# Deformable convolution in a fused block: shared patches around base points instead of eight-row windows per tap

## The edit

The image, padded to an 18x18 grid of base points, is cut into 9 bands of 3 blocks of 2x6 base points. A patch of 4x8 pixels around each block holds all that an offset of at most 1 can reach, and it is the same for all nine taps: a tap's window moves with the tap, so the base point of a position is position + tap. A weight tile has four images x 32 patch pixels on its 128 columns, so one transpose serves four images. The patches of the source come from VectorE's 32x32 block transposes. Sampling uses diagonal 32x32 tiles of TensorE, one image each, with all nine taps in the columns. Offsets are computed with positions on partitions from the start, in four parts (group x half image). Products of all parts but none of the samples come before the branch. The sampled maps are evacuated in bands by ScalarE and VectorE, and nine full matmuls contract them.

The core of the diff (the dense form for far offsets changes too and is left out):

```diff
-                for w, r in enumerate(LOCAL_ROWS):
-                    mm = pe.transpose(bank[2 + g][:, w * P:(w + 1) * P], gn[g][:, r * W:(r + WR) * W], ident)
...
+            def sources(g):
+                dve.wait_ge(s["pad_done"], g + 1)
+                for bc in range(ACROSS):
+                    dve.transpose(src[g][:, bc::ACROSS, :], windows(g, bc)).then_inc(s["src_done"], 1)
...
+            def hats(q):
+                dve.wait_ge(s["off_done"], q + 1)
...
+                for a, n in ((0, slice(0, WIN_R)), (1, slice(WIN_R, WIN_R + WIN_C))):
+                    o = off[:, q, :, a].rearrange("p (b k) -> p b k", b=GB).unsqueeze(3)
+                    dve.tensor_tensor(d[:, :, :, n], base[:, :, :, n],
+                                      o.broadcast_to([P, GB, TAPS, n.stop - n.start]), ALU.add).then_inc(s["dist"], 1)
...
+                link(dve.scalar_tensor_tensor(out=flat, in0=flat, scalar=-1.0, in1=flat, op0=ALU.mult, op1=ALU.max))
+                dve.tensor_scalar(flat, flat, 1.0, 1.0, ALU.min, ALU.subtract).then_inc(s["hat_done"], 1)
+            def products(q):
...
+                for b in range(GB):
+                    dve.tensor_tensor(prod[q][:, :, b].rearrange("p k (r c) -> p k r c", r=WIN_R),
+                                      d[:, b, :, 0:WIN_R].unsqueeze(3).broadcast_to([P, TAPS, WIN_R, WIN_C]),
+                                      d[:, b, :, WIN_R:].unsqueeze(2).broadcast_to([P, TAPS, WIN_R, WIN_C]),
+                                      ALU.mult).then_inc(s["prod"], 1)
...
             for g in range(G):
                 group_norm(g)
+            for g in range(G):
+                sources(g)
+            for q in range(PARTS):
+                if q == PARTS - 1:
+                    largest()
+                hats(q)
+                if q == PARTS - 1:
+                    decide()
+                products(q)
             dve.wait_ge(s["near_done"], 1)
...
+            def sides(g):
+                act.copy(gn[g][:, 0, 1:H + 1, 1:W], mid[:, :, 0:W - 1]).then_inc(s["gn_side"], 1)
+                act.copy(gn[g][:, 2, 1:H + 1, 0:W - 1], mid[:, :, 1:W]).then_inc(s["gn_side"], 1)
...
+            def weights(q):
...
+                for ky in range(KS):
+                    f = q * KS + ky
+                    act.wait_ge(s["tr_bank"], f + 1)
+                    act.copy(tap_rows(g, ky)[:, :, h * P:(h + 1) * P],
+                             ring[f % RING][:, 0:KS * P].rearrange("p (k q) -> p k q", k=KS)).then_inc(s["evac"], 1)
...
+            def band(n):
+                act.wait_ge(s["band_mm"], n + 1)
+                g, br = divmod(n, BANDS)
+                act.copy(samp[g][:, :, 2 * br * BASE:2 * (br + 1) * BASE],
+                         smp_ps[n % 3][:, 0:BAND].rearrange("p (k n) -> p k n", k=TAPS)).then_inc(s["band_act"], 1)
...
+            def offsets(q):
...
+                pe.matmul(out, at["ones"][0:1, :], b_off[:], start=True, stop=False, skip_group_check=True)
...
+                        mm = pe.matmul(out, rows[:, o:o + P], w_off[:, ky * KS + kx, :], start=False,
+                                       stop=(kx == 2 and ky == KS - 1), skip_group_check=True)
...
+            def transposes(q):
...
+                    for kx in range(KS):
+                        mm = pe.transpose(ring[f % RING][:, kx * P:(kx + 1) * P],
+                                          prod[q][:, ky * KS + kx].rearrange("p b n -> p (b n)"), ident)
...
+            def sample(n):
...
+                for bc in range(ACROSS):
+                    for b in range(GB):
+                        rows = slice(b * C, (b + 1) * C)
+                        mm = pe.matmul(out[rows, :, :, 6 * bc:6 * bc + 6], src[g][rows, br * ACROSS + bc, :],
+                                       around(g, br, bc)[rows], start=True, stop=True, tile_position=(b * C, b * C),
+                                       skip_group_check=True)
...
+            def contract(mode, g):
...
+                    mm = pe.matmul(conv_ps[:, 0:T], w_k[:, k, :], u[:, ky:ky + H, kx:kx + W], start=(k == 0),
+                                   stop=(k == TAPS - 1))
...
+                    transposes(2)
+                    for n in range(BANDS):
+                        if n == 4:
+                            transposes(3)
+                        sample(n)
+                    sample(BANDS)
+                    contract(mode, 0)
+                    for n in range(BANDS + 1, BANDS + 5):
+                        sample(n)
+                center(0, 0)
+                if mode == "near":
+                    for n in range(BANDS + 5, 2 * BANDS):
+                        sample(n)
...
+                contract(mode, 1)
...
             keep_busy(5)
+            offsets(0)
+            offsets(1)
+            offsets(2)
+            transposes(0)
+            offsets(3)
             count_near()
+            transposes(1)
             pe.wait_ge(s["near_done"], 1)
```

More of the change, by code:

```diff
@@ L24 @@
 G = B // GB
[L25 to L33, removed]
+HALVES = 2
+PARTS = G * HALVES
 OC = 2 * TAPS
-HATS = {"local": 4, "dense": 2}
 RING = 3
+WIN_R, WIN_C = 4, 8
+WIN = WIN_R * WIN_C
+BASE = H + 2
+BANDS, ACROSS = BASE // 2, BASE // 6
+BLOCKS = BANDS * ACROSS
+BAND = TAPS * 2 * BASE
+ROW_PITCH = 3 * T + 13
+TAP_PITCH = T - 1
 def constants():
@@ L45, in constants @@
     t["same_image"] = (img[:, None] == img[None, :])
[L47 to L52, removed]
-    k = np.arange(TAPS)
[L54 to L59, removed]
+    row, col = p // W, p % W
+    k = np.arange(TAPS)
+    up, left = (row[:, None] + k // KS) % 2, (col[:, None] + k % KS) % 6
+    t["near_base"] = np.concatenate([up[..., None] + 1 - np.arange(WIN_R), left[..., None] + 1 - np.arange(WIN_C)], axis=2)
+    t["far_y"] = np.stack([row + h * (H // 2) for h in range(HALVES)], 1)[:, :, None, None] \
+        + (k // KS - 1)[None, None, :, None] - np.arange(H)
+    t["far_x"] = (col[:, None] + (k % KS - 1)[None])[..., None] - np.arange(W)
+    t["ones"] = np.ones((P, P))
     t["step_identity"] = (ch[:, None] == np.arange(C)[None]) * float(T * HEADS)
@@ L71, in constants @@
     return {n: np.ascontiguousarray(a.reshape(P, -1).astype(np.float32)) for n, a in t.items()}
-FIRST = ("identity", "pick_offsets")
+FIRST = ("near_base", "ones")
 def build(nc, ap):
@@ L115, in build @@
         gn_r = sb("gn_r", [P, G, 6])
[L116 to L122, removed]
-        is_far = ctx.enter_context(nc.sbuf_tensor("is_far", [1, 1], mybir.dt.int32))
[L124 to L129, removed]
+        gn = [sb(f"gn{g}", [P, KS, H + 2, W]) for g in range(G)]
+        gn_pad = [sb(f"gn_pad{g}", [P, H + 4, W + 4]) for g in range(G)]
+        src = [sb(f"src{g}", [P, BLOCKS, C]) for g in range(G)]
+        off = sb("off", [P, PARTS, GB * TAPS, 2])
+        near_max = sb("near_max", [P, 2])
+        is_far = ctx.enter_context(nc.sbuf_tensor("is_far", [1, 1], mybir.dt.int32))
+        hat = [sb(f"hat{q}", [P, GB * TAPS, WIN_R + WIN_C]) for q in range(PARTS)]
+        prod = [sb(f"prod{q}", [P, TAPS, GB, WIN]) for q in range(PARTS)]
+        wts = [sb(f"wts{g}", [P, 2600]) for g in range(G)]
+        samp = [sb(f"samp{g}", [P, TAPS, BASE * BASE]) for g in range(G)]
+        far_gn = [sb(f"far_gn{g}", [P, 2, P]) for g in range(G)]
+        far_hat = sb("far_hat", [P, GB, TAPS, H + W])
+        far_prod = sb("far_prod", [P, 2, T])
+        far_wts = sb("far_wts", [P, 2, 2, P])
         x1 = [sb(f"x1_{g}", [P, T]) for g in range(G)]
@@ L194, in build, with tap_rows, around, windows @@
         block = ctx.enter_context(nc.Block())
[L196 to L211, removed]
+        def tap_rows(g, ky):
+            return wts[g][:, ky * ROW_PITCH:ky * ROW_PITCH + KS * T].rearrange("p (k q) -> p k q", k=KS)
+        def around(g, br, bc):
+            o = 2 * br * W + 6 * bc
+            w = wts[g][:, o:o + TAPS * TAP_PITCH].rearrange("p (k n) -> p k n", k=TAPS)
+            return w[:, :, 0:2 * W].rearrange("p k (r c) -> p k r c", r=2)[:, :, :, 0:6]
+        def windows(g, bc):
+            pitch = W + 4
+            return bass.AP(gn_pad[g], 6 * bc, [[(H + 4) * pitch, P], [2 * pitch, BANDS], [pitch, WIN_R], [1, WIN_C]])
+        def on_act(n):
+            return (n - BANDS) % 2 == 1 if n >= BANDS else n < 5
+        def bands(act, n):
+            return sum(on_act(i) == act for i in range(n))
         @block.sync
@@ L306, in group_norm @@
                 link(dve.reciprocal(r[:, g, 4:5], r[:, g, 1:2]))
[L307 to L313, removed]
@@ new lines, in far_band, with far_convolve @@
+            def far_band(g, h, k, n):
+                ky, kx = divmod(k, KS)
+                dve.wait_ge(s["f_mm"], n + 1)
+                to = samp[g][:, k].rearrange("p (r c) -> p r c", r=BASE)
+                dve.tensor_copy(to[:, h * (H // 2) + ky:(h + 1) * (H // 2) + ky, kx:kx + W],
+                                smp_ps[n % 2][:, 0:P].rearrange("p (r c) -> p r c", c=W)).then_inc(s["far_samp"], 1)
+            def far_convolve():
```

(212 more changed lines are left out.)

350 lines of the change are left out of this document (90 added, 260 removed).

## The computation

```python
x = x + _L0_conv_ref(_gn(x), w_off, b_off, w_dcn)      # x: (8, 32, 16, 16)

offset = conv3x3(x, w_off) + b_off                      # 18 maps: dy, dx of 9 taps
y  = base_y + dy                                        # base_y = row + ky - 1
xc = base_x + dx
sampled = v00*(1-wy)*(1-wx) + v01*(1-wy)*wx + v10*wy*(1-wx) + v11*wy*wx
out = einsum('bckhw,ock->bohw', sampled, w_dcn)         # 9 taps, 32 -> 32 channels
```

## The kernel as it stood

| what | value |
|---|---|
| time, median of 3 runs | 108.65 us (102.69 to 108.67) |
| profiled execution: its time | 102.69 us |
| profiled execution: its span | 100.8 us |
| mean granted TensorE clock | 0.966 |
| TensorE matmul busy | 82.6 us (82%), 1616 instructions |
| TensorE weight load busy | 63.6 us (63%) |
| VectorE busy | 49.5 us (49%), 94 instructions |
| ScalarE busy | 46.2 us (46%), 100 instructions |
| GpSimd busy | 9.9 us (10%), 13 instructions |

### Its profile

The page is one execution under the profiler, slowest core; times in us unless marked ns, Lnnn a source line. Parts: engine busy times, 40 slices in busy tenths (PEclk is TensorE's granted clock), DMA queues, the critical chain, the costliest instruction groups (busy, mean ns, idle before and its releaser), DMA issues. The chain is left out here.

```text
span 100.8 us, 3546 instructions
## 1 busy us (share of the span) xinstructions
PE 82.6 (82%) x1616; PEld 63.6 (63%) x1616; DVE 49.5 (49%) x94; ACT 46.2 (46%) x100; POOL 9.9 (10%) x13
## 2 busy tenths in 40 slices
PE   5999993308999999999999998878566678479990
PEld 4856672105988878858887956656445454276970
DVE  0450297399999499469637124302010214385230
ACT  5130168103797797656585344435124123455411
POOL 6000092791000000000000000000000000000000
PEclk9999999955699999999999999999999999999999
DMA  2998000000000000000000000000000000000003
GB/s 69 283 340 241 13 0 0 13 0 7 0 0 7 0 0 7 0 0 7 0 0 0 7 7 0 7 0 7 10 0 7 7 0 7 0 0 0 7 0 104
DMA packets 2385, 2.90 MB, mean 29 GB/s; under 512 B 688, under 2 KB 1856, under 8 KB 2368
## 3 DMA queue, kind: packets, MB, share of 16 engines
q1 hardware_dynamic: 2080, 2.18, 6.9%
q10 hardware_dynamic: 288, 0.46, 1.4%
HBM read 2.38 MB, written 0.26 MB: 26 GB/s over the span
## 5 line engine op out<-in xcount | busy, mean ns | idle before, releaser
L581 ACT COPY wts<-banks 128x512 f32<-128x512 f32 x36 | 19.2, 593 | 13.6 <-PE banks L743 13.6
L348 DVE TENSOR_TENSOR hats<-hat_y,hat_x 128x1152 f32<-128x1152 f32 (+2 forms) x17 | 24.3, 1468 | 1.8 <-issue 1.6
L743 PE MATMUL banks<-table,hats 128*128 128x128 f32 x144 | 20.9, 295 | 4.2 <-issue 3.9
L743 PEld LDWEIGHTS banks<-table,hats 128*128 128x128 f32 x144 | 17.0, 151 | 6.5 <-issue 4.4
L764 PE MATMUL banks<-wts,gn_t 128*32 128x128 f32 x256 | 12.2, 281 | 0.0
L764 PEld LDWEIGHTS banks<-wts,gn_t 128*32 128x32 f32 x256 | 7.2, 108 | 2.3 <-issue 1.5
L702 PE MATMUL banks<-gn_pad,w_off 128*72 128x256 f32 x36 | 8.6, 394 | 0.0
L768 PE MATMUL banks<-wts,gn_t 128*32 128x64 f32 x64 | 8.4, 219 | 0.0
L702 PEld LDWEIGHTS banks<-gn_pad,w_off 128*72 128x72 f32 x36 | 5.3, 150 | 2.9 <-issue 0.4
L262 POOL TENSOR_TENSOR hat_y<-table,off_t 128x576 f32<-128x576 f32 (+1 forms) x3 | 6.1, 2032 | 10.1 <-DVE off_t L472 10.1
L768 PEld LDWEIGHTS banks<-wts,gn_t 128*32 128x32 f32 x64 | 7.0, 110 | 0.0
(11 more groups left out here) (118 smaller groups left out, 105.9 us busy)
## 6 DMA issues: line engine op xcount, KB each, us to landing
table<-in_table SPq DMA_DIRECT2D x1, 644.5 KB, 5.6
w<-in_w SPq DMA_DIRECT2D x2, 256.0 KB, 3.3
w_off<-in_w_off ACTq DMA_DIRECT2D x1, 324.0 KB, 3.2
x_in<-in_x SPq DMA_DIRECT2D x2, 128.0 KB, 3.1
q_t<-in_q_t SPq DMA_DIRECT2D x1, 128.0 KB, 3.5
v_t<-in_v_t SPq DMA_DIRECT2D x1, 128.0 KB, 4.7
gate_w<-in_gate_w SPq DMA_DIRECT2D x1, 128.0 KB, 3.3
out<-y SPq DMA_DIRECT2D x1, 128.0 KB, 1.7
```

The source lines that it names most:

```text
L348: dve.tensor_tensor(out[:, taps], hy[:, taps].unsqueeze(3).broadcast_to([P, n, nr, W]), hx[:, taps].unsqueeze(2).broadcast_to([P, n, nr, W ...
L581: act.copy(wts[:, n % 2, 512 * i:512 * i + 512], ring[f % RING][:]).then_inc(s["evac"], 1)
L743: mm = pe.transpose(ring[f % RING][:, (slot % 4) * P:(slot % 4 + 1) * P], hats_of(mode, u)[:, i * P:(i + 1) * P], ident)
```

## On the chip

The kernel now needs 8.1% less time.

The kernel after the change took 98.83 us (median of 12 runs, 94.17 to 107.47) against 105.31 us before (median of 12, 102.51 to 108.67). The ratio is 0.9186 (95% interval 0.9139 to 0.9233): 8% faster.

The account below looks back on a forecast made before the run. TensorE was taken to set the pace from group norm to the last sum into x1. Terms -14.4 - 1 + 4 + 3 + 2 = -6.4 us, with perhaps 4 more from overlapping, near -10: 96 us, range 90 to 103.

Parts of the forecast that it names:

- The main cause: Convolution between group norm and last sum into x1: 36 transposes instead of 144 remove 108 x 0.133 = 14.4 us from TensorE.
- TensorE's part alone: Same stretch: ScalarE's copies and VectorE's products also shrink, but neither was alone the limit, so their savings are not counted.
- The 4 us without a source: Overlapping of products and copies with waits gives back perhaps 4 us more, from -6.4 to near -10 us.
- Sampling: TensorE's sampling matmuls: 18 bands at 0.5 us, four tiles side by side, 9 us against about 10 before, -1 us.
- The contraction: TensorE's contraction of the sampled maps: 18 full matmuls of 256 columns at 0.48 us, 8.7 us, about 4 us more.
- The front: Ahead of the branch, on VectorE: block transposes, then four rounds of about 3 us each; flag some 3 us later.
- the price of the branch: From flag to TensorE's restart: the idle time behind the branch, 3.91 us before the change, stays.
- The clock: TensorE's granted clock, 0.74 on average in the idle time behind the branch, may stay low for 2 us longer.
- The strongest way to the other side: Sampling's diagonal tiles do not overlap: a band costs about 1.5 to 2 us, sampling 20 us more, time near 112 us.

Follow-up runs that it names:

- the 93.76 us run: The changed kernel as it is, run again for a second trace: 94.37 us median, 93.64 fastest of 4; the profile shown is of its 93.76 us run.

## Review

### Why the prediction was right, and which terms were off

The forecast was about 10 us less, 96 us, for reasons on TensorE's path. The measured gain is 8% (ratio 0.9186, interval 0.9139 to 0.9233), 6.5 us between the medians and 8.80 us between the spans of two traces, 100.8 and 92.0 us. Direction and main cause were right; that the total came so close is partly luck, since its terms were off by up to 3.4 us, some one way and some the other.

**The main cause.** TensorE sets the pace of the convolution behind the branch, and the change takes most of its transposes away: 144 become 36, because one transpose serves four images. The stretch from TensorE's restart to the last sum into x1 fell from 37.91 to 27.14 us. TensorE was busy for 37.41 us of it before and for 25.82 us after. With each transpose of the new kernel issued four times, so that their number is 144 again, the fastest run went from 93.64 to 103.86 us, and the gain was gone. That run does not restore the old cost in its old place: in its trace 4.6 us of the loss lie in this stretch, and most of the rest ahead of it, where half of the new kernel's transposes stand. The term itself was put at 108 x 0.133 = 14.4 us; the transposes' busy time fell from 20.9 us to 1.15 + 2.18 + 2.15 + 1.20 = 6.7 us, by 14.2 us.

**What else had to shrink with them.** The prediction counted TensorE's part alone, on the ground that copies and products were no limit by themselves. For the kernel before that is true only while the transposes are there. With three of four transposes left out of it, and products and copies kept, a cut reckoned at 13.2 us lowered the median by 7.1 us (104.72 to 97.58). Part of the difference is VectorE, which then worked without a gap for 22 us; part is that the transposes left, in twos and threes, took 10.6 us busy and not a quarter of 20.9; and the clock was lower in that trace. So the smaller and earlier products of the new kernel (VectorE's busy time behind the branch fell from 26.93 to 5.94 us) help the cut in transposes to count; how much of the gain needs them was not measured alone. Nor are the copies free: with each of the new kernel's 12 weight copies done three times, its fastest run went from 93.64 to 98.88 us.

**The 4 us without a source.** The forecast added 4 us for "the overlapping of products and copies with waits", with no row behind them. What the traces have that its other terms lack is something else: 18 of the 36 transposes that are left, 1.15 + 2.18 = 3.3 us, moved ahead of the branch, into time in which TensorE waited for VectorE or for the flag in any case.

**Sampling was mis-sized.** Forecast: a band 0.5 us, 9 us in all, 1 us less than before. Measured: 0.64 us a band at the full clock (3.82 us for six), 0.8 us for the first four (3.27 us, granted clock 0.79), and 12.5 us busy in all. Before, a unit of 1.83 us less its 1.20 us of transposes gives 0.63 us, 10.1 us for sixteen. So sampling grew by 2.4 us where a fall of 1 was forecast. That the tiles overlap, on which the forecast hung, is borne out: with the same matmuls issued image by image, a band took 1.07 us and the fastest run 103.95 us instead of 93.64, as much lost as with the transposes issued four times.

**The contraction** was forecast at 8.7 us, 4 us more than before. It took 8.3 us against 4.2 + 1.4 = 5.6 us, 2.7 us more.

**The front** was forecast 3 us later. The flag came at 21.16 instead of 17.56 us, 3.60 us later, and the price of the branch stayed: 4.84 us from flag to TensorE's first work, 4.94 before. The cause is in VectorE's timeline: block transposes, then three parts of hats and products at 3.25 us each, without a gap, ahead of the search for the largest offset, and the hats of the fourth part ahead of the decision, which could have been taken 1.3 us earlier by the end of the count that it needs (19.70 us). With the search and the decision one part earlier the kernel took 96.72 us at best, not better; its one trace had TensorE at half pace in the offsets. There too TensorE restarted 4.75 us behind the flag, and not at a fixed distance from the end of the products, so the restart goes with the flag.

**The clock** was forecast to cost 2 us more. In the traces compared it is the same behind the branch: a mean of 0.94 of full in both kernels, with nine transposes in 2.15 us instead of 1.20 at the start of the new one. Ahead of that it is lower after the change (0.94 instead of 1.00 in the front, 0.50 instead of 0.75 from the flag to the restart), with no wait that follows from it. In other runs a cost of the forecast's size does occur: in the other trace of the new kernel, of a run of 103.15 us, the third and fourth offset parts took 3.91 and 4.12 us instead of 2.23, and TensorE restarted at 28.46 us, 2.5 us later.

**A gain that no term had.** The attention stretch, in which the two kernels do the same work, fell from 25.38 to 23.80 us. TensorE's matmuls there waited for nothing the profile shows for 2.2 + 1.4 + 0.5 = 4.1 us before and 1.1 + 1.1 + 0.3 = 2.5 us after, which is the 1.6 us. Why these gaps are shorter was not tried, and they differ between runs of the same attention code: with the new kernel's transposes issued four times, the stretch took 24.51 us, also at the full clock. A difference of 0.7 us thus arises with no change to that stage, and how much of the 1.6 us belongs to the change is open.

**The sum with measured terms.** Behind the branch the transposes fell by 20.9 - 3.4 = 17.5 us (half of those left stand ahead of it now); with +2.4 for sampling and +2.7 for the contraction that makes -12.4. Groups overlap, so TensorE's busy time fell by 37.41 - 25.82 = 11.6 us, and its idle time rose from 0.50 to 1.32 us, which gives the -10.8 of the stretch. Then -10.8 + 3.6 - 0.1 - 1.6 = -8.9 us, within rounding of 8.80. The strongest way to the other side, tiles that do not overlap and a time near 112 us, did not come about; the run with less overlap, 103.95 us at best, shows that the danger was real.

### What to carry to other kernels

Before cutting the work of the engine that sets the pace, read how full the next engine is in the same stretch: here a cut reckoned at 13 us brought 7, and VectorE worked without a gap for 22 us of that run. Work moved ahead of a branch is only free while the flag does not stand behind it in some engine's order. When small matmuls are packed into diagonal tiles as here, issue them so that the tile changes each time; the order alone was worth 10 us of 94.

### What the runs showed of the hardware that was not expected

The granted clock fell while TensorE was busy without a gap. With the transposes issued four times, windows of the front show TensorE busy for 3.70 of 3.70 us and 3.87 of 3.87 us at clocks of 0.57 and 0.50:

```profile
8.50:12.20 3.70, 3.70 (x21) 3.52 (x19) 3.60 (x11) 0.00 (x1) 0.00 (x0) 0.57 0.43 150
12.83:16.70 3.87, 3.87 (x19) 3.87 (x19) 2.96 (x8) 0.00 (x0) 0.00 (x0) 0.50 0.00 0
```

It had been busy since 3.39 us, with the same offset matmuls that ran at the full clock in the trace of the 93.76 us run. The fourfold transposes come later and are not the cause: in the trace of the unchanged new kernel's 103.15 us run the clock was 0.54 from 10.70 to 14.40 us, with TensorE busy throughout. The Trainium skill, page "TensorE: Matmul & The Clock Gate", section "What's actually happening", describes the lower level as the default that activity releases. The traces show a fall that this does not account for: the engine was busy all through it.

The record of the clock can also be at odds with the durations. In the kernel with the earlier flag, 18 offset records took 4.12 us, as at half clock elsewhere, in windows whose granted clock is given as 1.00 (a run of the new kernel with a mean recorded clock of 0.983 took 103.16 us, one with 0.945 took 94.17):

```profile
10.96:15.00 4.04, 4.04 (x19) 3.91 (x18) 2.96 (x8) 0.00 (x0) 0.00 (x0) 1.00 0.00 0
```

And with sampling image by image the clock stayed at 0.50 for the first ten bands, although TensorE was busy in all of that window too. After the change it rose within the first four (0.79 over them). One trace, of a run of 114.2 us, does not show that the order is the cause:

```profile
36.56:46.20 9.64, 9.64 (x145) 9.08 (x144) 1.98 (x4) 0.91 (x2) 0.00 (x0) 0.50 0.01 2
```
